# Delta rule with 16x16 blocks inverted on GpSimd: order of the key work and shape of the block transfers

**Profiler page.** One profiled execution on the slowest core, in us unless ns is written; L12 is line 12 of the kernel. 1 busy time (PEld: TensorE's weight loads), 2 busy tenths in 40 slices (PEclk: granted clock), 3 DMA queues, 4 the chain that ended last, 5 costly groups with the idle time before them and its releaser, 6 DMA issues. The chain is left out here.

```text
span 2580.2 us, 55839 instructions
## 1 busy us (share of the span) xinstructions
PE 2226.0 (86%) x20626; PEld 1954.6 (76%) x20626; DVE 1552.3 (60%) x3989; ACT 1054.9 (41%) x2630; POOL 784.4 (30%) x785
## 2 busy tenths in 40 slices
PE   7758888898878717889869999999599999999998
PEld 3357887788767707888847777777499999999998
DVE  1544334433433594656559999999666666767674
ACT  2422122212211305555536666666244444444433
POOL 0011011101110027556017777777421211212120
PEclk9967567766777658899989999999799999999999
DMA  8000000000000301111000000000000000000000
GB/s 196 1 7 5 2 7 8 7 3 6 7 7 1 102 21 56 37 36 43 6 1 3 3 3 3 3 3 3 1 7 7 12 6 12 7 12 6 6 13 13
DMA packets 70555, 43.97 MB, mean 17 GB/s; under 512 B 34616, under 2 KB 64312, under 8 KB 69944
## 3 DMA queue, kind: packets, MB, share of 16 engines
q1 hardware_dynamic: 64440, 28.91, 4.9%
q0 software_dynamic: 5888, 12.07, 1.6%
HBM read 26.97 MB, written 13.98 MB: 16 GB/s over the span
## 5 line engine op out<-in xcount | busy, mean ns | idle before, releaser
L1935 ACT ACTIVATE w<-banks,b 128x384 f32<-128x384 f32 (+1 forms) x512 | 259.4, 572 | 393.2 <-PE banks L2009 393.2
L1991 PE MATMUL banks<-w,w 128*128 128x128 f32 (+1 forms) x3072 | 364.2, 276 | 0.0
L1991 PEld LDWEIGHTS banks<-w,w 128*128 128x128 f32 (+1 forms) x3072 | 350.5, 189 | 9.1 <-issue 8.7
L1526 PE MATMUL banks<-qT,w 64*64 64x128 f32 x4608 | 272.2, 271 | 14.1 <-DVE eb L1429 11.5
L1534 PE MATMUL banks<-eb,w 64*64 64x128 f32 x4608 | 272.4, 271 | 0.7 <-DVE eb L1429 0.7
L1526 PEld LDWEIGHTS banks<-qT,w 64*64 64x64 f32 x4608 | 249.3, 133 | 28.6 <-DVE eb L1429 16.3
L1836 DVE SCALAR_TENSOR_TENSOR h<-banks,t_wt,h 128x128 f32 (+3 forms) x672 | 183.7, 342 | 117.0 <-PE banks L1991 114.3
L1534 PEld LDWEIGHTS banks<-eb,w 64*64 64x64 f32 x4608 | 249.2, 133 | 1.3 <-DVE eb L1429 1.0
L1494 POOL TENSOR_TENSOR t<-eb 128x768 f32<-128x768 f32 x96 | 175.6, 1829 | 133.3 <-ACT eb L1474 120.9
L1429 DVE TENSOR_TENSOR eb<-eb,rd 128x1536 f32<-128x1536 f32 x96 | 210.8, 2195 | 1.6 <-ACT rd L1483 1.6
L1106 POOL DMA_INDIRECT xg<-xs,rowu x184 | 179.4, 975 | 105.1 <-issue 53.9
(11 more groups left out here) (286 smaller groups left out, 4787.9 us busy)
## 6 DMA issues: line engine op xcount, KB each, us to landing
out<-h SPq DMA_DIRECT2D x16, 320.0 KB
xs<-r_xl SPq DMA_DIRECT2D x16, 192.0 KB, 2.8
h<-in_xT SPq DMA_DIRECT2D x4, 750.0 KB, 15.2
h<-in_xT SPq DMA_DIRECT2D x4, 749.0 KB, 18.2
xg<-xs,rowu POOLq DMA_INDIRECT x184, 2.5
xs<-r_xl SPq DMA_DIRECT2D x16, 128.0 KB
w<-in_L_ffn_w1T SPq DMA_DIRECT2D x1, 1024.0 KB
blocks<-NT SPq DMA_DIRECT2D x64, 12.0 KB, 1.6
```

Of the source, the lines that this page charges most:

```text
L1526: last = nc.tensor.matmul(lbanks(n)[place(n, hd), v, :], k.Kt[half(hd), v, :], qT[half(hd), n // NC % 2, (n % NC) * P:(n % NC + 1) * P], s ...
L1935: nc.scalar.activation(gb[u % 2][:, f, s * GW:s * GW + NFREE[s]], k.ps[:, order.bank(n), 0:NFREE[s]], ACT.Relu, bias=k.b1_1[:, 2 * e + f:2 ...
L1991: last = nc.tensor.matmul(k.psf[0:n, o:o + P], gb[u % 2][:, f, c * P:c * P + n], k.w2_1[:, 2 * e + f, :], start=(f == 0), stop=(f == 1))
```

**Starting point.**

- time, median of 3 runs (lowest to highest): 2575.99 us (2569.44 to 2581.54)
- time of the profiled execution: 2582.08 us
- its span: 2580.2 us
- busy share of TensorE, VectorE, ScalarE, GpSimd: 86%, 60%, 41%, 30%
- mean granted clock of TensorE: 0.872
- 190 to 780 us (most of the delta phase): TensorE busy, granted clock: 505.00 of 590 us, 0.70
- in it, 390 to 394 us (chunk 0 of a pair): granted clock: 0.50
- in it, 402 to 406 us (chunks 2 and 3 of it): granted clock: 1.00

**Reference program.**

```python
def _L0_attn_ref(x, Wg, bg, Wlr, blr, Wo, bo):
    g = x @ Wg.T + bg
    q, k, v = jnp.split(g, 3, axis=-1)
    lr = x @ Wlr.T + blr
    k = k / jnp.linalg.norm(k, axis=-1, keepdims=True)
    def step(S, kv_t):
        k_t, v_t = kv_t
        u_t = v_t - jnp.einsum('nc,ncd->nd', k_t, S)
        S = S + k_t[:, :, None] * u_t[:, None, :]
        return (S, u_t)
    ...
    kv = jnp.einsum('ntk,ntv->nkv', k, lr * u)
    y = jnp.einsum('nsk,nkv->nsv', q, kv)
    return y @ Wo.T + bo
```

**Patch.** Four things change. TensorE transposes the next pair's keys after chunk 0 and multiplies them after chunk 1 (before: after 1 and 2), with ScalarE's copies and VectorE's masking a chunk sooner as well. The normed inputs of the pair after it are made in chunks 3 and 4 instead of 1 and 2. The unit keys (`unit_keys`: reciprocal and product) are computed in the first of the levels instead of in chunk 0. And the diagonal is moved as four 32x32 blocks instead of eight 16x16 ones; DRAM holds 4 x 12 x 32 x 32 values, and the 16x16 blocks are read from it and written to it in two transfers each, whose contiguous runs are 16 values long. The second half of the DRAM tensor is filled with zeros once, at the start of the phase, so that the off-diagonal parts of the 32x32 blocks are zero.

```diff
--- before.py
+++ after.py
@@ -356,7 +356,9 @@
     stack, sb, sem = phase_scope(nc, k)
     with stack:
         BS = 16
+        BIG = 2 * BS
         NB = P // BS
+        HB = NB // 2 * 12
         INV = 2 * (BS - 2) + 1
         xl = sb("d_xl", [P, 4, GC, P])
         yb = sb("yb", [P, 4, GC, P])
@@ -384,8 +386,8 @@
         normed, turned, moved = sem("d_normed"), sem("d_turned"), sem("d_moved")
         kv_ps, kv_ready, squared, rooted, rk_ready = (sem(x) for x in ("kv_ps", "kv_ready", "k_sq", "k_root", "rk_ready"))
         kh_ready, kT_ps, kT_ready, gram_ps, reset = (sem(x) for x in ("kh_ready", "kT_ps", "kT_ready", "gram_ps", "d_reset"))
-        near, nb_out, nb_in, inv, db_in, db_out, w_ps, w_ready, x_ps, d_ready, t_ps, dt_ready = (
-            sem(x) for x in ("near", "nb_out", "nb_in", "inv", "db_in", "db_out", "w_ps", "w_ready", "x_ps", "d_ready", "t_ps", "dt_ready"))
+        near, nb_out, nb_in, inv, db_in, db_out, zeroed, w_ps, w_ready, x_ps, d_ready, t_ps, dt_ready = (
+            sem(x) for x in ("near", "nb_out", "nb_in", "inv", "db_in", "db_out", "d_zeroed", "w_ps", "w_ready", "x_ps", "d_ready", "t_ps", "dt_ready"))
         r_ps, r_ready, u_ps, u_ready, sk_ps, s_ready = (
             sem(x) for x in ("r_ps", "r_ready", "u_ps", "u_ready", "sk_ps", "s_ready"))
         kvs_ready, pt_ps, pt_ready, m_ps, m_ready, bb_ready, y_ps, yb_ready, h_ready, counted = (
@@ -472,7 +474,7 @@
                     nc.vector.tensor_tensor(seq(W, par), k.ps[:, par * 4, 0:GW].rearrange("p (c t) -> p c t", t=HALF),
                                             bc(k.cmask[:, lv, :], NC, HALF), ALU.mult).then_inc(w_ready, 1)
 
-                def levels(i, first):
+                def levels(i, first, q=None):
                     for par in range(2):
                         masked(i, L0, par)
                     for lv in range(L0, LV):
@@ -485,6 +487,8 @@
                         if lv < LV - 1:
                             for par in range(2):
                                 masked(i, lv + 1, par)
+                        if lv == L0 and q is not None:
+                            unit_keys(i + 1, q)
                         if lv < L0 + 2 and not first:
                             stats(i - 1, lv - L0)
 
@@ -513,13 +517,11 @@
                             nc.vector.tensor_scalar(UU[:, par, P:2 * P], k.ps[:, par * 4, 0:P],
                                                     kvl[:, p, par * NC + c, 2 * C:2 * C + 1], None, ALU.mult)
                             nc.vector.tensor_copy(UU[:, par, 0:P], k.ps[:, par * 4, 0:P]).then_inc(u_ready, 1)
-                        if c == 0 and not last_pair:
-                            unit_keys(i + 1, q)
-                        if c == 3 and not last_pair:
+                        if c == 2 and not last_pair:
                             for par in range(2):
                                 gram(i + 1, par)
-                        if c in (1, 2) and more:
-                            for g in (2 * c - 2, 2 * c - 1):
+                        if c in (3, 4) and more:
+                            for g in (2 * c - 6, 2 * c - 5):
                                 dve.wait_ge(turned, i * 4 + (g + 5))
                                 norm(i + 2, g)
                     for par in range(2):
@@ -536,7 +538,7 @@
                     if more:
                         part(i + 2, p, range(12))
                     if not last_pair:
-                        levels(i + 1, False)
+                        levels(i + 1, False, p if more else None)
 
                 nc.vector.memset(rk[:], 0.0).then_inc(rk_ready, 1)
                 dve.sem_inc(yb_ready, 4)
@@ -550,7 +552,7 @@
                 for par in range(2):
                     gram(0, par)
                 part(1, 1, range(12))
-                levels(0, True)
+                levels(0, True, 1)
                 all_pairs(dve, body)
                 for par in range(2):
                     stats(PAIRS - 1, par)
@@ -560,8 +562,8 @@
             def _(pool):
                 def invert(i):
 
-                    pool.wait_ge(nb_in, i * 16 + 16)
-                    pool.wait_ge(db_in, i * 16 + 16)
+                    pool.wait_ge(nb_in, i * 32 + 32)
+                    pool.wait_ge(db_in, i * 32 + 32)
                     nc.gpsimd.tensor_tensor(Db[:], k.eye16[:].rearrange("p (i c) -> p i c", c=BS), Nb[:].rearrange("p j i -> p i j"), ALU.subtract).then_inc(inv, 1)
                     for j in range(1, BS - 1):
                         n = BS - 1 - j
@@ -580,7 +582,7 @@
                                                 ALU.add).then_inc(h_ready, 1)
 
                 pool.sem_inc(h_ready, 4)
-                pool.sem_inc(db_in, 16)
+                nc.gpsimd.memset(W[0:HB, 0:8, :], 0.0).then_inc(zeroed, 1)
                 invert(0)
                 with pool.Fori(0, PAIRS - 1) as i:
                     invert(i + 1)
@@ -589,22 +591,33 @@
 
             @block.sync
             def _(sp):
+                sp.wait_ge(zeroed, 1)
+                for x in range(2):
+                    sp.dma_start(k.blocks[1].rearrange("b m j i -> (b m) (j i)")[:, x * 512:(x + 1) * 512],
+                                 flat(W[0:HB, 0:8, :])).then_inc(db_in, 16)
                 for i in range(PAIRS):
                     sp.wait_ge(near, 2 * i + 2)
                     if i:
                         sp.wait_ge(inv, INV * i)
-                    for b in range(NB):
-                        at = slice(b * BS, (b + 1) * BS)
+                    for b in range(P // BIG):
+                        at = slice(b * BIG, (b + 1) * BIG)
                         sp.dma_start(k.blocks[0, b].rearrange("m j i -> j m i"), NT[at, :, at]).then_inc(nb_out, 16)
-                    sp.wait_ge(nb_out, 16 * NB * (i + 1))
-                    sp.dma_start(Nb[:], k.blocks[0].rearrange("b m j i -> (b m) j i")).then_inc(nb_in, 16)
+                    sp.wait_ge(nb_out, 16 * (P // BIG) * (i + 1))
+                    for x in range(2):
+                        lo = slice(x * BS, (x + 1) * BS)
+                        sp.dma_start(Nb[x * HB:(x + 1) * HB], k.blocks[0].rearrange("b m j i -> (b m) j i")[:, lo, lo]).then_inc(
+                            nb_in, 16)
                     sp.wait_ge(inv, INV * (i + 1))
-                    sp.dma_start(k.blocks[1].rearrange("b m i c -> (b m) i c"), Db[:]).then_inc(db_in, 16)
-                    sp.wait_ge(db_in, 16 * (i + 2))
+                    sp.wait_ge(db_in, 32 * i + 32)
+                    for x in range(2):
+                        lo = slice(x * BS, (x + 1) * BS)
+                        sp.dma_start(k.blocks[1].rearrange("b m j i -> (b m) j i")[:, lo, lo], Db[x * HB:(x + 1) * HB]).then_inc(
+                            db_in, 16)
+                    sp.wait_ge(db_in, 32 * i + 64)
                     sp.wait_ge(reset, 2 * i + 2)
-                    for b in range(NB):
-                        at = slice(b * BS, (b + 1) * BS)
-                        sp.dma_start(D[at, :, at], k.blocks[1, b].rearrange("m i c -> i m c")).then_inc(db_out, 16)
+                    for b in range(P // BIG):
+                        at = slice(b * BIG, (b + 1) * BIG)
+                        sp.dma_start(D[at, :, at], k.blocks[1, b].rearrange("m j i -> j m i")).then_inc(db_out, 16)
 
             @block.scalar
             def _(act):
@@ -643,7 +656,7 @@
                 def body(i, p, before_last, last_pair):
                     q = 1 - p
                     for c in range(NC):
-                        if c == 2 and not last_pair:
+                        if c == 1 and not last_pair:
                             keys(i + 1, q)
                         for par in range(2):
                             act.wait_ge(sk_ps, i * 12 + (c * 2 + par + 1))
@@ -715,7 +728,7 @@
 
                 def turn(i, lv, par, more=False):
                     if lv < L0:
-                        pe.wait_ge(db_out, i * (16 * NB) + 16 * NB)
+                        pe.wait_ge(db_out, i * (16 * P // BIG) + 16 * P // BIG)
                         if more:
                             pe.wait_ge(kv_ready, i * 12 + 24)
                     else:
@@ -778,8 +791,8 @@
                             pe.wait_ge(u_ready, i * 12 + (c * 2 + par + 1))
                             nc.tensor.matmul(k.ps[:, par * 4 + 1, 0:2 * P], kh[0:n, p, par * NC + c, :], UU[0:n, par, :],
                                              start=(c == 0), stop=True, skip_group_check=True).then_inc(sk_ps, 1)
-                        if c in (1, 2) and not last_pair:
-                            fronts(i + 1, q, ("unit", "gram")[c - 1])
+                        if c in (0, 1) and not last_pair:
+                            fronts(i + 1, q, ("unit", "gram")[c])
                     for par in range(2):
 
                         pe.wait_ge(kvs_ready, i * 2 + (par + 1))
@@ -2134,7 +2147,7 @@
 
         k.identb = sb("identb", [P, P], BF16)
```

(2 more changed lines are left out.)

**Estimate beforehand.** It took TensorE's wait for the inverted blocks in D as the bound; 2.6 + 0.3 + 2.4 - 4 = 1.3, so about 1 us a pair over eight pairs, 8 us, gave 2568 us, range 2515 to 2600.

**Effect.** New time over old: 0.9676, so faster.

The changed kernel takes 2493.27 us (median; 2479.95 to 2505.75) against 2576.17 us for the kernel before in the same comparison: a ratio of 0.9676, 95% interval 0.965 to 0.9701, so 3.2% faster. The forecast was 2568 us with a range of 2515 to 2600: the direction of the point holds, its size doesn't.

A forecast was written before the change was run, and what follows sets the result against it.

The forecast's parts named there:

- the clock got one chance in ten: TensorE's levels: with the wait gone and the clock held, some 15 us a pair less, to about 2460 us; one in ten.
- seven waits: Steady part of the delta-rule phase: TensorE waits seven times for inverted blocks in D, 56.2 us in all, longest 14.3 us.
- Multiplying the next pair's keys a chunk sooner: Gram matrix a chunk sooner: path to D starts about 3.6 us sooner, counted as 2.6 us gain a pair.
- the normed inputs: The norms' products leave the first chunk for a stretch where VectorE is mostly idle: about 0.3 us gain.
- The transposes of the keys in a slower chunk 0: Key transposes move to the first chunk, where the clock is still low: 1 us taken off the gain.
- The outer moves: Store of the blocks and loads of D: four transfers for eight save perhaps 1.2 us each, 2.4 us in the sum.
- the rival that it goes by pieces: DMA issue goes by pieces: no outer gain, 3 us more per inner move, 3 us net a pair, about 2600 us.
- The inner moves: Load and store of the compact blocks, 1536 pieces for 96: 1 to 3 us more each, 4 us in the sum.

**Why the prediction was wrong.**

**The main cause.** The kernel got 83 us faster mainly since TensorE's clock no longer falls ahead of the levels. Before, TensorE idled about 7 us per pair until the inverted blocks had landed, its granted clock went from 1.00 to 0.50 (2.4 to 1.2 GHz) in that wait, and all the levels, 41 us of matmuls in a pair, ran at 0.50. The change cuts the wait to about 1.3 us, the levels start at 1.00 and hold it for their first half, and in a middle pair they take 30.6 us. Over six pairs TensorE's busy time for the same 2208 matmul records fell by 80 us, and its idle time by 16 us. What shows the cause is a run of the kernel before with the wait left in its full length but filled with 60 unused transposes: with no transfer shorter it took 2480.8 us against 2577.05 us, 3.8% less, and its levels ran at 1.00 and took 21 us. The Trainium skill states the pattern in "TensorE: Matmul & The Clock Gate", section "HAM oscillation — how this bites in real kernels": a wait for DMA that recurs in every tile throttles the clock anew each time. The traces here agree: over the middle pairs of all runs the levels ran at 0.50, from their start or within 1 us of it, after every wait of 2.27 us or more, and started at 1.00 after every wait of 1.96 us or less.

**The step that failed: the clock got one chance in ten.** The prediction named the case that the wait goes and the clock holds, and sized it at 15 us a pair, to about 2460 us. Measured over six pairs it was 16.0 us a pair, the shorter wait included. It put this aside because full activity in the levels doesn't bring the clock back. What it had seen in the profile shows only that a lowered clock stays down there, not that a full clock would fall there. The kernel before has no row of the levels entered at full clock, so the profile left the question open; the prediction read it as nearly settled. In the kernel before with its waits filled by unused transposes, so that at most 1.96 us of idleness stood ahead of the levels and next to none in them, the levels of all six middle pairs held 1.00 to their end.

**The term that was mis-sized: the wait.** The forecast was about 1.3 us less a pair, rounded to 1 and taken over eight pairs, though it had counted seven waits; the wait got 5.6 us less (6.98 to 1.35).
- Multiplying the next pair's keys a chunk sooner was counted as 2.9 us, with 0.3 us for the normed inputs. Measured from the first store to the end of the keys' projection, it is 4.1 us (21.09 against 16.95 us). The transposes of the keys in a slower chunk 0 were charged as a loss, but they stand ahead of the first store, and the slack of the path is counted behind it. The chunk by which the path starts sooner is worth 3.3 us. The normed inputs, counted as a small gain, stand behind the first store now: the step from chunk 4 to chunk 5 went from 3.05 to 3.88 us, 0.8 us more in which the blocks travel.
- The outer moves were 2.4 us less together in the forecast, and 3.3 us measured: out of NT 4.87 became 3.17 us, into D 5.13 became 3.57 us. Four issues took 1.85 us, eight took 3.67, though each of the four moves twice as many pieces. Issue goes by the number of transfers here, so the rival that it goes by pieces, and that the kernel gets slower by it, is refuted too.
- The inner moves, cut from 96 to 1536 pieces, were charged 4 us together, and cost 1.6: the load went from 1.96 to 2.62 us and the store from 1.69 to 2.64. Two issues of 768 pieces took 0.87 us, 0.44 each, about as much as a transfer of 192 pieces (0.46). The charge came from dividing an issue time by pieces, when that time belonged to eight transfers.

**What of it was right.** The wait for the blocks is where the change acts, and as long as the clock still falls in the wait, the time goes by what the wait gets shorter. With only the order of the work changed and the eight transfers kept, TensorE still idled 3.4 us and the kernel took 2550 us; with only the transfers changed it still idled 5.8 us, and the kernel took 2571 us. The two make 1.5% together. The other 1.7% of the measured 3.2% is a step that no sum of shorter waits holds: it comes when the remaining idleness no longer lowers the clock.

**A cost that wasn't foreseen.** The unit keys were moved out of chunk 0 to where VectorE seemed idle. At half clock they fit there: with only the order changed, and the levels at 0.50, TensorE had no such wait. With the levels at full clock TensorE is ready sooner and waits 1.74 us for VectorE, and in the trace the clock falls to 0.50 behind that gap. With the gap filled by 15 unused transposes the changed kernel took 2434 us, with the unit keys put back into chunk 0 it took 2441 us, against 2493 us as it is. So the move, one of the change's four parts, gave back 2.1 to 2.7%, as one goes by these medians or by the ratios to the kernel before.

**What stays open.** The clock stays low through 41 us of levels in which TensorE is busy all the time, and comes back in the first chunks. In the changed kernel with 15 unused transposes inside the levels it came back at these transposes, in each of the three pairs whose levels had started at 0.50. So the levels can regain the clock, but why those transposes raise it, and the matmuls of the levels don't, no run tells. Nor was it tried whether the two remedies add up (the wait filled, and the unit keys out of the levels), what the idleness between the levels and chunk 0 costs, or what the keys and the normed inputs are worth apart.

**What to carry to other kernels.**

When TensorE waits once per round of a loop, read the granted clock behind the wait before pricing it: here a wait of 7 us cost some 18 us more per round, nearly all in slow matmuls, as the run shows that filled it, and shortening it to 5.8 or 3.4 us paid little, where 1.3 us let the clock hold. To learn what such a wait really costs, fill it with matmuls that nobody reads and change nothing else; check in the trace that the filling reaches to its end, for 26 transposes left 4.15 us and showed nothing where 60 showed 3.8%. And once the clock is back, look for gaps that the slow clock had hidden.

**What the runs showed of the hardware.**

- A gap of 1.74 us inside the levels was followed by a clock of 0.50 in each of the six middle pairs, while gaps of up to 1.96 us ahead of the levels weren't. So the length of a gap alone doesn't decide in this kernel. Ahead of the levels 2.27 us was the shortest gap that was followed by 0.50. In the run with only the order changed the gap ahead of the levels was 3.35 us, and the clock was still 1.00 for most of it.
- Transposes kept the clock up: 60 of them in 6.71 us (0.11 us each) ahead of levels at 1.00. The Trainium skill, "TensorE: Matmul & The Clock Gate", section "Part 4: PE-mode transpose", says that transposes don't count as busy in the same way for the clock. In this case they served, and the measurement decides: 15 of them inside levels that ran at 0.50 were even followed by 1.00, three times out of three.
- In a group, a DMA issue on SyncE took 0.44 to 0.46 us whether it moved 192, 384 or 768 pieces; a single one with 96 pieces took 0.31 us. Pieces show in the landing instead: the median for a compact load went from 1.9 us (96 pieces) to 2.3 us (768 pieces in each of two), for a compact store from 1.7 to 2.1 us.
